# A GRU step whose reset gate is summed from kept and fresh parts, and its neighbours reordered

### Which function is being tuned?

```python
def cell(h, x):
    gi = x @ W_ih + b_ih
    gh = h @ W_hh + b_hh
    i_r, i_z, i_n = jnp.split(gi, 3, axis=-1)
    h_r, h_z, h_n = jnp.split(gh, 3, axis=-1)
    r = jax.nn.sigmoid(i_r + h_r)
    z = jax.nn.sigmoid(i_z + h_z)
    n = jnp.tanh(i_n + r * h_n)
    h_new = (1.0 - z) * n + z * h
...
x = x + attention(gru(cond_2048, x))
x = x + experts(conv(x, cond_2048) + b)
```

### What was edited?

In the steps, kept (z times the old state) and fresh ((z - 1) times the candidate, in the kernel's scaling) are each transposed on VectorE. The reset gate's state products are made from these two transposes, with a copy of its weights halved for kept, so that there are 32 small products for it in place of 16. Candidate and update gate still use the transposed new state. The update gate's input products move ahead, with a bank for each parity. One loop holds all 32 steps, without projections in it. The keys of steps 0 to 29 of the first half batch are projected after the last step's products, those of the last two steps follow, and then the queries. The last state is split on ScalarE and VectorE instead of GpSimd. In the prologue the loads are issued in another order, and the large weight load waits for the second step. In the tail the residual is turned and copied in two halves at other places, and the split of the convolution's result is cut in five pieces instead of four.

```diff
+Y_PIECES = ((0, 0, BH), (0, BH, BATCH), (1, 0, QB), (1, QB, BH), (1, BH, BATCH))
+Y_FIRST = 3
...
-WARM = 18
-KEEP = 11
-KEEP_C = 5
+R, N, Z = range(3)
+WARM = 20
+KEEP_C = 4
...
+            sp.dma_start(bias_raw[:, :], gate_bias).then_inc(bias_loaded, 16)
             sp.dma_start(wih, w_ih).then_inc(wih_loaded, 16)
-            sp.dma_start(whh, w_hh).then_inc(whh_loaded, 16)
-
-            sp.wait_ge(whh_loaded, 16)
+            sp.dma_start(whh[:, R], w_hh[:, R]).then_inc(whh_loaded[0], 16)
+            sp.dma_start(whh[:, N:Z + 1], w_hh[:, N:Z + 1]).then_inc(whh_loaded[1], 16)
             sp.dma_start(xT[:, :, X_FIRST:STEPS, :], x_t[:, :, X_FIRST:STEPS, :]).then_inc(x_loaded, 16)
+
+            sp.wait_ge(update_gates, 2)
...
             def gru_inputs(t, u):
                 pe.wait_ge(reset_ready, t + 1)
                 pe.matmul(gate_r, ones16[:, :], bias16[:, CW:2 * CW], start=True, stop=False, skip_group_check=True)
+                pe.matmul(bank_z(u)[:, 0:CW], ones16[:, :], bias16[:, 3 * CW:4 * CW], start=True, stop=False, skip_group_check=True)
...
+                add_input(ps_s[:, 0, :], slice(0, CW), R, u)
+                add_input(bank_z(u), slice(0, CW), Z, u)
+                add_input(ps_o[:, u, :], slice(0, CW), N, u).then_inc(x_projected, 1)
...
             def gru_state(t, u):
-                pe.wait_ge(fresh_ready, t + 1)
-                pe.matmul(gate_z, ones16[:, :], bias16[:, 3 * CW:4 * CW], start=True, stop=False, skip_group_check=True)
-                add_input(ps_s[:, 1, :], slice(0, CW), slice(2 * CW, 3 * CW), u).then_inc(x_projected, 1)
-                pe.wait_ge(whh_loaded, 16)
+                half = whh_half.rearrange("p (k c g) -> p k c g", k=KC, c=CB)
+                pe.wait_ge(half_ready, 1)
+                pe.wait_ge(kept_turned, t + 1)
+                add_state(ps_s[:, 0, :], slice(0, CW), by_batch(keptT), half, last=False)
+                pe.wait_ge(fresh_turned, t + 1)
+                add_state(ps_s[:, 0, :], slice(0, CW), by_batch(freshT), whh[:, R]).then_inc(reset_gates, 1)
                 pe.wait_ge(state_ready, t + 1)
-                add_state(ps_s[:, 0, :], slice(0, CW), slice(0, CW), u).then_inc(reset_gates, 1)
-                add_state(ps_o[:, u, :], slice(CW, 2 * CW), slice(CW, 2 * CW), u).then_inc(cand_gates, 1)
-                add_state(ps_s[:, 1, :], slice(0, CW), slice(2 * CW, 3 * CW), u).then_inc(update_gates, 1)
...
+                add_state(ps_o[:, u, :], slice(CW, 2 * CW), stateT[:, 1 - u], whh[:, N]).then_inc(cand_gates, 1)
+                add_state(bank_z(u), slice(0, CW), stateT[:, 1 - u], whh[:, Z]).then_inc(update_gates, 1)
...
-            with pe.Fori(0, A_HALF) as i:
+            pe.wait_ge(whh_loaded[1], 16)
+            with pe.Fori(0, A_LOOPS) as i:
...
-            with pe.Fori(0, A_HALF - 2) as i:
-                for u in range(2):
-                    gru_inputs(i * 2 + (STEPS // 2 + u), u)
-                    project_chunk(i, u)
-                    gru_state(i * 2 + (STEPS // 2 + u), u)
-            for t in range(STEPS - 4, STEPS):
...
-            keep_clock(KEEP, ps_s[:, 0, :])
-            for pair in range(2):
-                project_chunk(A_HALF - 1, pair).then_inc(qk_projected, 1)
+
+            pe.wait_ge(hs_saved, STEPS)
+            for part in range(2):
+                project_part(0, part, slice(0, STEPS - 2))
+            pe.wait_ge(hs_saved, STEPS + 1)
+            pe.wait_ge(last_split, 1)
+            for part in range(2):
+                mm = project_part(0, part, slice(STEPS - 2, STEPS))
+            mm.then_inc(qk_projected, 1)
+
+            pe.wait_ge(fresh_ready, STEPS + 1)
+            for part in range(2):
+                mm = project_part(1, part, slice(0, STEPS))
+            mm.then_inc(qk_projected, 1)
...
-            turn_residual(1).then_inc(residual_turned, 1)
+            turn_residual(1, range(TILES_H)).then_inc(residual_turned, 1)
             convolve(1)
+            turn_residual(1, range(TILES_H, TILES)).then_inc(residual_turned, 1)
...
+            spread_k(1, 0, early)
             exponent(0, 1)
-            spread_k(1, 0, range(PER_GROUP))
+            spread_k(1, 0, late)
+            head_o(0, 0)
             spread_p(0, 1, range(TILE_B // 2))
-            head_o(0, 0)
...
             take_residual(0)
-            take_residual(1)
-            head_y(0, 0)
-            head_y(0, 1)
-            head_y(1, 0)
-            head_y(1, 1)
+            for n in range(len(Y_PIECES)):
+                head_y(n)
...
                     head_hidden(n, e, first)
+                    if first and e == 0:
+                        take_residual(1)
...
+                    dve.wait_ge(state_new, t + 1)
                     dve.wait_ge(update_ready, t + 1)
...
+                    nc.vector.scalar_tensor_tensor(kept, update(u), 1.0, state[:, :], ALU.add, ALU.mult).then_inc(kept_ready, 1)
+                    dve.wait_ge(kept_ready, t + 1)
+                    nc.vector.transpose(keptT, kept).then_inc(kept_turned, 1)
                     dve.wait_ge(cand_ready, t + 1)
...
+                    nc.vector.scalar_tensor_tensor(fresh[:, :], update(u), 1.0, cand[:, 1, :], ALU.subtract, ALU.mult)\
                         .then_inc(fresh_ready, 1)
                     dve.wait_ge(fresh_ready, t + 2)
...
+                    nc.vector.transpose(freshT, fresh[:, :]).then_inc(fresh_turned, 1)
+                    nc.vector.scalar_tensor_tensor(state[:, :], kept, 0.5, fresh[:, :], ALU.mult, ALU.add).then_inc(state_new, 1)
+
+                    dve.wait_ge(hs_saved, t + 1)
                     dve.wait_ge(state_new, t + 2)
                     nc.vector.transpose(stateT[:, u, :, :].rearrange("p e b -> p (e b)"), state[:, :]).then_inc(state_ready, 1)
```

More of the change, by code:

```diff
@@ L86 @@
 A_LOOPS = STEPS // 2
-A_HALF = A_LOOPS // 2
 A_SPLIT, A_SPLIT_2, A_SPLIT_END = 3, 9, A_LOOPS - 2
@@ L92 @@
 SPLIT_COLS = SPLIT_STEP * SPLITS
-CHUNK = STEPS // A_HALF
 X_FIRST = 4
-WARM = 18
-KEEP = 11
-KEEP_C = 5
+R, N, Z = range(3)
+WARM = 20
+KEEP_C = 4
 ROT = 6
@@ L128, in block_kernel @@
         hs_lo = sb("hs_lo", [P, KC, BATCH, STEPS], F16)
-        w_gru = sb("w_gru", [P, 2, KC, CB, 3 * CW])
+        w_gru = sb("w_gru", [P, 2, 3, KC, CB, CW])
         wih, whh = w_gru[:, 0], w_gru[:, 1]
@@ L165, in block_kernel, with by_batch @@
         prods = arena[:, 2 * qk_cols:4 * qk_cols].rearrange("p (u n c) -> p u n c", u=2, n=2)
-        conv_raw = w_gru[:, :, :, :, :].rearrange("p a k c g -> p (a k c g)")[:, 0:CH_GROUPS * STEPS]\
+        gru_room = turned[:, :, :, :].rearrange("p a r t -> p (a r t)")
+        keptT, freshT = (gru_room[:, n * CW:(n + 1) * CW] for n in range(2))
+        whh_half = soft[:, :, :, :].rearrange("p a r t -> p (a r t)")[:, 0:KC * CB * CW]
+        def by_batch(a):
+            return a.rearrange("p (k b) -> p k b", k=KC)
+        conv_raw = w_gru[:, :, :, :, :, :].rearrange("p a n k c g -> p (a n k c g)")[:, 0:CH_GROUPS * STEPS]\
             .rearrange("p (g t) -> p g t", g=CH_GROUPS)
@@ L205, in v_w, with bank_z, update @@
             return w[:, V_AT + k * VW:V_AT + (k + 1) * VW]
-        gate_r, gate_z, update = ps_s[:, 0, 0:CW], ps_s[:, 1, 0:CW], ps_s[:, 1, CW:2 * CW]
+        gate_r = ps_s[:, 0, 0:CW]
         bias_n = bias16[:, :].rearrange("p (a n c) -> p a n c", a=2, n=2)[:, :, 0, :]
+        def bank_z(u):
+            return ps_s[:, 1, :] if u == 0 else ps_qk[:, 3, :]
+        def update(u):
+            return bank_z(u)[:, CW:2 * CW]
         def gate_n(u):
@@ L233, in block_kernel @@
         wih_loaded = sem("wih_loaded")
-        whh_loaded = sem("whh_loaded")
+        whh_loaded = [sem(f"whh_loaded{part}") for part in range(2)]
+        half_ready = sem("half_ready")
         bias_loaded = sem("bias_loaded")
@@ L258, in block_kernel @@
         kept_ready = sem("kept_ready")
+        kept_turned = sem("kept_turned")
         fresh_ready = sem("fresh_ready")
+        fresh_turned = sem("fresh_turned")
         state_new = sem("state_new")
@@ L263, in block_kernel @@
         hs_saved = sem("hs_saved")
+        last_headed = sem("last_headed")
+        last_split = sem("last_split")
         w_scaled = sem("w_scaled")
@@ L380, in three, with add_input, add_state @@
                 return pe.matmul(ps, a_hi, b_hi, start=False, stop=last)
-            def add_input(bank, cols, w_cols, u):
+            def add_input(bank, cols, gate, u):
                 for k in range(KC):
                     for c in range(CB):
-                        mm = pe.matmul(bank[BATCH * c:BATCH * (c + 1), cols], x_now[:, u, k, :], wih[:, k, c, w_cols],
+                        mm = pe.matmul(bank[BATCH * c:BATCH * (c + 1), cols], x_now[:, u, k, :], wih[:, gate, k, c, :],
                                        start=False, stop=False, skip_group_check=True)
                 return mm
-            def add_state(bank, cols, w_cols, u):
+            def add_state(bank, cols, rows, w, last=True):
                 for k in range(KC):
```

(114 more changed lines are left out.)

7 lines of the change are left out of this document (removed).

### Where does the old version spend its time?

One profiled execution on the slowest core, in us unless ns is written; L12 is line 12 of the kernel. 1 busy time (PEld: TensorE's weight loads), 2 busy tenths in 40 slices (PEclk: granted clock), 3 DMA queues, 4 the chain that ended last, 5 costly groups with the idle time before them and its releaser, 6 DMA issues.

```text
span 403.7 us, 16101 instructions
## 1 busy us (share of the span) xinstructions
PE 385.3 (95%) x6714; PEld 276.3 (68%) x6714; DVE 292.8 (73%) x646; ACT 237.4 (59%) x442; POOL 233.1 (58%) x181
## 2 busy tenths in 40 slices
PE   8888899989979999999999999999999989999996
PEld 4666778875636567666666665665667677888884
DVE  1555544446889969869868878688678976987886
ACT  2346656637688487386586586585677553344332
POOL 9435666664866549949759769669999500000000
PEclk9999999999999999999999999999999998999999
DMA  5960000002010100200301201100000000000000
GB/s 203 427 239 0 2 2 0 0 5 106 2 54 2 54 0 0 104 0 0 104 0 43 60 0 52 52 0 26 26 2 4 0 3 2 2 26 15 14 26 26
DMA packets 5993, 16.98 MB, mean 42 GB/s; under 512 B 976, under 2 KB 2512, under 8 KB 5584
## 3 DMA queue, kind: packets, MB, share of 16 engines
q1 hardware_dynamic: 5408, 16.32, 11.3%
q10 hardware_dynamic: 560, 0.30, 0.3%
HBM read 15.57 MB, written 1.05 MB: 41 GB/s over the span
## 4 chain that ended last, share of the span: by engine, by line
PE 75%; DVE 11%; ACT 5%; issue 3%; POOL 3%; DMA 2%; DVEq 0%; ACTq 0%
PE ps_qk L378 10%; PE ps_qk L379 9%; PE ps_qk L380 9%; PE ps_s L503 6%; PE ps_o L519 5%; PE ps_s L389 4%; PE ps_s L396 4%; PE ps_s L378 4%; PE ps_s L379 4%; PE ps_s L380 4%; PE ps_o L380 3%; PE ps_o L379 3%; PE ps_o L378 3%; ACT k_bd L736 2%; PE ps_o L396 2%
## 5 line engine op out<-in xcount | busy, mean ns | idle before, releaser
L1244 POOL TENSOR_TENSOR arena<-arena 128x1024 f32<-128x1024 f32 x32 | 75.5, 2363 | 46.8 <-DVE arena L932 46.8
L736 ACT COPY k_bd<-arena 32x1024 f32<-32x1024 f32 x64 | 66.8, 1044 | 3.9 <-POOL arena L1244 2.9
L928 DVE TENSOR_TENSOR arena<-ps_qk,tab 128x1024 f32<-128x1024 f32 x32 | 38.8, 1214 | 26.8 <-PE ps_qk L380 26.8
L378 PE MATMUL ps_qk<-hs_hi,w_lo 128*128 128x512 f16 (+2 forms) x184 | 53.6, 315 | 1.9 <-DVE arena L932 1.9
L760 ACT COPY p_bd<-turned 32x512 f32<-32x512 f32 x64 | 39.4, 616 | 25.7 <-DVE turned L961 24.8
L379 PE MATMUL ps_qk<-hs_lo,w_hi 128*128 128x512 f16 (+2 forms) x184 | 53.4, 314 | 0.0
L380 PE MATMUL ps_qk<-hs_hi,w_hi 128*128 128x512 f16 (+2 forms) x184 | 53.4, 314 | 0.0
L378 PE MATMUL ps_s<-o_hi,w_lo 128*128 (+1 forms) x128 | 35.7, 279 | 2.2 <-DVE o_lo L1062 2.2
L379 PE MATMUL ps_s<-o_lo,w_hi 128*128 (+1 forms) x128 | 35.7, 279 | 0.0
L380 PE MATMUL ps_s<-o_hi,w_hi 128*128 (+1 forms) x128 | 35.6, 278 | 0.0
L378 PE MATMUL ps_o<-w_hi,hs_lo 128*128 128x256 f16 x128 | 34.9, 273 | 0.2 <-ACT v_s L753 0.2
(11 more groups left out here) (150 smaller groups left out, 1009.1 us busy)
## 6 DMA issues: line engine op xcount, KB each, us to landing
raw_qk<-w_qk_dram SPq DMA_DIRECT2D x6, 512.0 KB, 3.3
arena<-w_first_dram SPq DMA_DIRECT2D x1, 2520.0 KB, 11.7
arena<-w_first_dram SPq DMA_DIRECT2D x1, 2100.0 KB, 16.1
raw_v<-w_v_dram SPq DMA_DIRECT2D x7, 256.0 KB, 2.6
raw_o<-w_o_dram SPq DMA_DIRECT2D x7, 256.0 KB, 2.6
w_gru<-w_conv_dram SPq DMA_DIRECT2D x1, 1024.0 KB, 5.4
xT<-x_t_dram SPq DMA_DIRECT2D x1, 896.0 KB, 4.8
w_gru<-w_ih_dram SPq DMA_DIRECT2D x1, 768.0 KB, 4.8
```

What stands on the lines that cost most here:

```text
L378: pe.matmul(ps, a_lo, b_hi, start=first, stop=False)
L736: last = nc.scalar.copy(k_bd[rows, :, half * BH:(half + 1) * BH, h, :], k_s[rows, :, half * BH:(half + 1) * BH, :])
L928: nc.vector.tensor_tensor(into[:, 0].rearrange("p a b t -> p (a b) t"), src.rearrange("p a b t -> p (a b) t"), over(cos, 2 * BH), ALU.mult)
L1244: nc.gpsimd.tensor_tensor(into, both[:, 0], both[:, 1], ALU.add).then_inc(qk_rotated, 1)
```

### How long did it take before?

| | |
|---|---|
| time, median of three runs | 406.6 us (404.32 to 407.68) |
| profiled execution: its time, its span | 405.47 us, 403.7 us |
| granted TensorE clock, mean | 0.994 |
| busy: TensorE, VectorE, ScalarE, GpSimd | 95%, 73%, 59%, 58% |
| chain that ended last | TensorE 75%, VectorE 11%, ScalarE 5% |
| transposes of the state for steps 1 to 32 | 11.5 to 92.5 us |

### What was predicted before the run?

The prediction took link latency in the 32 recurrent steps' chain of small dependent operations as what counts, not TensorE's 95% busy share. Steps 1.6, issue gap 0.5 and tail 1.0 sum to 3.1 us: 406.6 to 403.5, said as 403, range 398 to 408.5.

### Faster or slower?

Run time went down by 1.3%.

The changed kernel takes 400.77 us (median of 4 runs, 400.3 to 401.19) against 405.88 us before (4 runs, of which the first three gave the 406.6 us above): a ratio of 0.9872, 95% interval 0.9826 to 0.9919. The execution profiled of it took 401.0 us, its span is 399.2 us, where the span before was 403.7 us.

The account below looks back on a forecast made before the run.

Parts of the forecast that it names:

- Steps: 32 recurrent steps: reset gate no longer waits for the state sum, candidate's products then bind; 0.05 us a step, 1.6 us.
- Issue gap in the last step: Last recurrent step: about 0.5 us lost to an issue gap in unrolled code, which one loop should remove; 0.5 us.
- Prologue: Before the recurrent steps: the change to the prologue was put at 0 us.
- Projections behind the last step: Projections leaving the loop return as full products behind the last step, where VectorE's rotation is ready late anyhow; 0 us.
- Tail: Tail: the second residual copy leaves the front of ScalarE, a copy of 1024 columns taking 1.04 us; 1.0 us gained.
- The rival, 410 us: Steps: if the update gate arrives later, kept's transpose lies on the chain, 0.1 us a step more; slower by over 1%: 0.16.

### Why was the prediction nearly right in the time and wrong in the sum?

Main cause: the largest part of the gain is the tail, not the recurrence. The tail is what stands ahead of the experts: the residual's turning and its two copies on ScalarE, and the split of the convolution's result. With the tail's reordering alone the old kernel went from 405.13 to 402.40 us, and over half of that is TensorE's clock: before, TensorE idled for 2.20 us ahead of the experts, and the granted clock then fell to 0.52 and 0.63 in two stretches of 2 us, mostly the lower of its two levels (1.2 GHz instead of 2.4). Nine more filler products (products whose result nobody reads) in that gap, with nothing else changed and nothing started earlier behind the last group, kept the clock at 1.00 and brought 1.6 us (405.13 to 403.52). The rest of the change, without the tail, brings some 1.5 to 2 us in runs of like clock, since most of what the steps win is spent again. The prediction of 403 us with 398 to 408.5 held 400.77, but its terms missed in both directions, and it started from 406.6 us, where 28 later runs of the kernel before have a median of 405.13. That its sum of 3.1 us came near the 4.4 to 5.1 us measured is luck: two terms that it took at nothing lost 3.7 us (the start of step 1, and the queries behind the last step), and the steps and the tail won more than it said.

The Trainium skill, "TensorE: Matmul & The Clock Gate", section "Wait — 56ns, not 53.3ns?", puts warm products N / 2.4 GHz plus some 2.5 ns apart and cold ones N / 1.2 GHz; for 256 columns that is an estimate of 109 and 213 ns. The trace agrees: 0.11 us apart where the clock is 1.00, 0.21 us where it fell.

- *Steps, 0.05 us each, 1.6 us in all.* The prediction held that the reset gate leaves the path and that the candidate's products then bind. That was right; the size was too small. A step fell from 2.58 to 2.45 us, 0.13 us, or 3.9 us over 30 steps. The error lies in the step that the new transpose delays the state sum "by up to 0.24 us, so the candidate gate's state products start about where they did". From fresh to the state sum it is 0.39 us instead of 0.26, so 0.13 us more and not 0.24. TensorE's first state product starts 0.30 us behind the start of the state's transpose instead of 0.39, and the candidate's products no longer follow 16 products of the reset gate, which took 0.22 us. From fresh to the candidate's products it is 0.97 us instead of 1.13. A second error hid the first: the candidate starts 0.59 us behind the first of its products, not the 0.43 to 0.5 us that the prediction took, so with the products in their old place there would have been no saving (an estimate: 1.13 and 0.59 us behind fresh, where the candidate stood 1.71 us behind it).
- *Issue gap in the last step (idle time of TensorE that nothing in the profile explains), 0.5 us.* The size was right, 0.47 us (3.05 us between the last two transposed states). Three more such delays of the old kernel, not in the prediction, are gone as well: 0.43 and 0.09 us where its second loop began (3.01 and 2.67 us between candidates, where 2.58 is the rule) and 0.07 us in the unrolled steps, 1.1 us with the last step. But the new loop has a gap in its second step, 3.25 us where 2.45 is the rule, so 0.8 us are lost again, net 0.3.
- *Prologue, 0.* Wrong: step 1 starts 1.52 us later. TensorE now waits for all recurrent weights before its first product of the step, at 9.64 us where it was 7.63; the trace names that transfer as what released it. Sending the large load of x later, behind these weights, gave back only 0.45 us of that, little more than the 0.36 us by which the start differs between two runs with the same prologue, and made the kernel slower as a whole (403.12 us): a gap of TensorE in the second step grew from 0.55 to 2.19 us, and behind it the granted clock fell to 0.56 and 0.59. Why the weights land later is open.
- *Projections behind the last step, 0, "where VectorE's rotation is ready late anyhow".* Wrong, and the clearest failed step. It holds for the first two of VectorE's rotations of queries and keys only. The third waits 2.79 us for TensorE, which has the queries to make first, and 2.2 us of lead go there. With the queries made of a third of the products (the two small terms left out) the third rotation came 1.73 us earlier behind the last state, and the kernel took 398.56 us instead of 400.77; 1.7 us of that are the products, the rest goes with an earlier start and a shorter gap in step 2 of that run.
- *Tail, 1.0 us.* The prediction took one copy out of ScalarE's way. That was right as far as it went: one copy of 1.01 us left ScalarE's front. What was missed is that the copies also waited for the whole residual to be turned, and above all that TensorE, kept waiting by them, idled for 2.20 us, behind which its clock fell. Measured 2.7 us, of which the clock alone 1.6. The residual's new place alone took TensorE's idle time from 2.20 to 0.38 us and the time to 403.24.
- *Start of attention, not named.* From the third rotation to the first update of x it is 31.69 us instead of 32.46, so 0.77 us; that the new order of rotations and softmax does it is not shown, no run tested that alone.
- *The rival, 410 us: kept's transpose would lie on the chain.* It did not: fresh starts 0.12 us behind the end of the candidate's tanh (42.57 to 42.69), where it was 0.10.

Sum by the two spans: step 1 and 2 -2.2, rest of the recurrence +4.8, projections -2.2, start of attention +0.8, tail up to the first hidden values +2.7, behind it +0.7: 4.5 us with the rounding, where the prediction had 3.1.

What stays open: how the timed gain splits to a few tenths. The kernel before scatters from 403.46 to 407.05 us as its clock falls by more or less (mean clock 0.992 to 0.999 over 28 runs), so the two halves, 2.7 us for the tail alone and 2.9 us for all but the tail by their medians, add up to more than the 4.4 us between the medians 405.13 and 400.77; by the traces they are 3.3 and 1.7.

### What carries over to other kernels?

Follow a lead through the trace milestone by milestone, not stage by stage: a chain made shorter is worth what is left of it where the next engine in line stops waiting, and work taken out of the chain's idle gaps can come back behind it, as the queries did here. Ahead of a dense TensorE stage, look for an idle gap and then at the granted clock of the windows behind it; a few filler products tell in one run how much of a gain there is clock and how much an earlier start.

### What was not expected of the hardware?

Behind an idle time of 2.20 us, with products back to back ahead of it, the clock fell to about half in the first products of the experts; in the kernels with 0.38 and 0.26 us it stayed at 1.00. With the load of x sent later a gap of 2.19 us stood in the second step, and there too the clock fell, to 0.56 and 0.59 in two stretches of 2 us, behind the small products of the steps. It did not fall equally in all runs: of the kernel before, the ten runs with a mean clock of 0.997 or more took 403.46 to 404.85 us, the six at 0.993 or less 405.18 to 407.05.

The gap without a visible releaser in the second step stood at the same instruction in all four traces with the new steps, the third of the 16 candidate products. It was 0.55 us long in the changed kernel, 0.28 us in the changed kernel with the old tail and in that with fewer query products, and 2.19 us when the load of x was sent later. The old loop's first pass had none, and its body was shorter (99 products a step against 115). That TensorE waits there for its instructions is a guess; no run tested it.
